# An eight-core network block: bias row, V bias, group sums, GpSimd rounding, minima, and the last head pair's values with tokens on partitions

**Profiler page.** How to read it: one execution, slowest core, us unless ns; L and a number is a source line. 1 busy time by engine, 2 the same in 40 slices (tenths; PEclk the granted TensorE clock), 3 DMA queues, 4 the chain that set the end, 5 groups by cost and what they waited for, 6 DMA issues and landing times.

```text
span 96.9 us, 1862 instructions; the slowest of 8 cores (95.5 to 96.9 us)
## 1 busy us (share of the span) xinstructions
PE 90.0 (93%) x665; PEld 77.5 (80%) x665; DVE 57.5 (59%) x195; ACT 46.6 (48%) x109; POOL 26.4 (27%) x52
## 2 busy tenths in 40 slices
PE   6699999989999985999999999999999999999980
PEld 3465888877654974868999998999999999898870
DVE  3303355359632395869375436765879798789830
ACT  0531101564454233624295558447787866750640
POOL 7570001999999993000000000023000000000000
PEclk9999999999999999999999999999999999999998
DMA  2989999970000000000000000000000000000001
GB/s 58 234 231 285 322 299 351 333 283 17 0 0 0 0 7 3 0 0 0 0 0 10 0 0 0 0 0 0 7 0 0 0 0 0 10 0 0 0 0 54
DMA packets 2234, 6.07 MB, mean 63 GB/s; under 512 B 401, under 2 KB 1202, under 8 KB 1970
## 3 DMA queue, kind: packets, MB, share of 16 engines
q1 hardware_dynamic: 1904, 5.77, 19.2%
q10 hardware_dynamic: 322, 0.19, 0.7%
HBM read 5.83 MB, written 0.13 MB: 61 GB/s over the span
## 4 chain that ended last, share of the span: by engine, by line
PE 82%; DVE 9%; DMA 3%; issue 2%; ACT 1%; DVEq 0%; ACTq 0%
PE PS L376 9%; PE PS L658 8%; PE PS L491 4%; PE PS L740 4%; PE PS L731 4%; PE PS L752 4%; DMA kqb<-dram_kqb 3%; PE PS L481 3%; PE PS L431 2%; PE PS L642 2%; PE PS L743 2%; PE PS L440 2%; PE PS L647 2%; PE PS L643 2%; PE PS L717 2%; PE PS L718 2%
## 5 line engine op out<-in xcount | busy, mean ns | idle before, releaser
L376 PE MATMUL PS<-zeros 128*128 128x128 f32 x104 | 15.4, 291 | 0.0
L376 PEld LDWEIGHTS PS<-zeros 128*128 128x128 f32 x104 | 13.9, 203 | 1.4 <-issue 1.3
L658 PE MATMUL PS<-w,hT 128*128 128x128 f32 x64 | 8.4, 278 | 0.0
L366 POOL TENSOR_TENSOR xs_hi<-xs,zeros 128x256 fp32r<-128x256 f32 x1 | 0.7, 726 | 27.5 <-DVE xs L1123 27.5
L658 PEld LDWEIGHTS PS<-w,hT 128*128 128x128 f32 x64 | 7.7, 191 | 0.5 <-issue 0.5
L1210 DVE SCALAR_TENSOR_TENSOR tok<-PS,comb,tok 128x128 f32<-128x128 f32 x16 | 4.9, 346 | 5.3 <-PE PS L658 5.3
L933 ACT ACTIVATE hT<-PS,in_b 128x256 f32<-128x256 f32 x16 | 6.6, 470 | 3.0 <-PE PS L658 2.9
L959 ACT ACTIVATE p<-PS,mn 128x256 f32<-128x256 f32 x16 | 6.7, 475 | 1.1 <-DVE mn L1231 0.6
L340 POOL TENSOR_TENSOR wfold<-wraw 128x1143 f32<-128x1143 f32 x3 | 6.3, 2086 | 0.0
L872 ACT ACTIVATE p<-PS 128x1024 f32<-128x1024 f32 x4 | 4.1, 1024 | 4.2 <-PE PS L481 4.2
L359 POOL TENSOR_TENSOR w_lo<-w,w_hi 128x256 fp32r<-128x256 f32 x8 | 5.9, 736 | 0.6
(11 more groups left out here) (265 smaller groups left out, 219.6 us busy)
## 6 DMA issues: line engine op xcount, KB each, us to landing
w<-dram_w SPq DMA_DIRECT2D x2, 1024.0 KB, 14.8
wraw<-dram_wv SPq DMA_DIRECT2D x1, 576.0 KB, 7.6
woT<-dram_wo SPq DMA_DIRECT2D x1, 576.0 KB, 9.0
wraw<-dram_wq SPq DMA_DIRECT2D x1, 576.0 KB, 9.8
wraw<-dram_wk SPq DMA_DIRECT2D x1, 576.0 KB, 11.6
wf1raw<-dram_wf SPq DMA_DIRECT2D x1, 256.0 KB, 15.0
wf<-dram_wf SPq DMA_DIRECT2D x1, 256.0 KB, 15.0
in_a<-dram_a SPq DMA_DIRECT2D x1, 208.0 KB, 3.1
```

The source lines that it names most:

```text
L376: pe.matmul(PS[:, bank, 0:P], zeros[:, 0:P], zeros[:, 0:P], start=True, stop=True)
L658: i = pe.matmul(PS[:, bank, at:at + C], hT[:, e % 2, hc, P * c:P * c + P], w2[:, e, hc, :], start=(hc == 0), stop=(hc == HC - 1))
```

**Timings so far.**

| what | before |
|---|---|
| device time, median of 3 (lowest to highest) | 98.72 us (98.63 to 98.95) |
| the profiled execution: its own time, and the span of the profile | 98.94 us, 96.9 us |
| busy share of TensorE, VectorE, ScalarE, GpSimd | 93%, 59%, 48%, 27% |
| chain that ended last, share by engine | TensorE 82%, VectorE 9%, DMA 3% |
| keep_clock (L376), share of the chain | 8.6% |
| first reader of the image's load (VectorE maximum, waiting for that DMA) starts at | 3.83 us |
| group norm, x1 written (L1035) to the q, k, v projections (L512) | 12.95 to 17.18 us |
| values(3), L491 x8 | 30.01 us, 0.99 us long |
| the last projection of L1 (L581) ends, the transposes of norm 2 (L588) start | 33.82 us, 37.51 us |
| L2 attention, scores (L606) start, outputs (L619) end | 39.37 us, 43.21 us |
| norm before the experts, transposes start | 45.86 us |
| norm before L3, VectorE's last normalised chunk ends, transposes start | 64.62 us, 65.07 us |

**Computes.**

```python
x = L0_conv(x)         # linear attention: softplus(Q), softplus(K), V = Wv x + bv, gated
x = L1_conv(x)         # below
t = to_tokens(x)
t = t + L2_attn(ln(t)) # below, one head of width 128
t = t + L2_ffn(ln(t))  # softmax router, top 2 of 8 experts, gelu
t = t + L3_attn(ln(t)) # 8 heads of width 128
t = t + L3_ffn(ln(t))  # Haar split, gelu MLP on the low band

def L1_conv(x):
    mean, var = xg.mean(-1), xg.var(-1)            # 32 groups of 4 channels, 256 tokens
    xn = (xg - mean) * rsqrt(var + 1e-5) * gamma + beta
    q, k, v = split(w_qkv @ xn + b_qkv)            # 8 heads of width 16
    attn = softmax(q.T @ k / 4)
    return x + w_proj @ (attn @ v) + b_proj

def L2_attn(x):
    att = softmax((x Wq.T + bq) @ (x Wk.T + bk).T)
    return att @ (x Wv.T + bv)
```

**Modification.**

- Bias row: kqb, 128 equal rows of 32 floats, becomes one row; VectorE first clears the tile, and ScalarE's DMA queue issues the load after that.
- V bias: the matmul that puts it in PSUM moves from after the last keep_clock of the group norm to ahead of it.
- Group sums: the mean comes from sums that accompany the write of x1 (accum_out), the variance from sums of (x1 - mean) * x1; the batch-statistics instructions and the matrix gdev go, and gamma is multiplied in early.
- GpSimd rounding: w1_hi and xs_hi are written by tensor_scalar, in place of tensor_tensor with zeros; the scaling of wf2 waits for norm 2 to be done.
- Minima: L2's scores are formed a second time with the operands swapped, the maxima are subtracted by a matmul with the identity, and the exponentials come out with keys on partitions, so the transposes and their copies go.
- Last head pair: its values are formed with the probabilities as weights, and so with tokens on partitions; each chunk of tokens is then divided, transposed and projected by itself. The third pair's values alone are copied and transposed.
- The counts of several keep_clock calls change.

```diff
-        gdev = sb("gdev", [P, P])
-        gnu, gy, gsc = sb("gnu", [P, 1]), sb("gy", [P, 1]), sb("gsc", [P, 1])
+        gtot, gnu, gsc = sb("gtot", [P, 1]), sb("gnu", [P, 1]), sb("gsc", [P, 1])
...
-            pool.tensor_tensor(gdev[:, :], ident, gmat, ALU.subtract).then_inc(gdev_ready, 1)
...
-                st.link(pool.tensor_tensor(w1_hi[:, e, :], w1[:, e, :], zeros[:, :], ALU.add))
+                st.link(pool.tensor_scalar(w1_hi[:, e, :], w1[:, e, :], 1.0, 0.0, ALU.mult, ALU.add))
                 pool.tensor_tensor(w1_lo[:, e, :], w1[:, e, :], w1_hi[:, e, :].bitcast(F32), ALU.subtract).then_inc(w1_split, 1)
+            pool.wait_ge(norm_done[0], NCH)
             pool.wait_ge(loaded["wf2"], 16)
             pool.tensor_scalar(wf2h[:, :, :], wf2[:, :, :], 0.5, 0.0, ALU.mult, ALU.add)
             pool.tensor_scalar(fb2h[:, :], bcol(B_FB2), 0.5, 0.0, ALU.mult, ALU.add).then_inc(wf2_scaled, 1)
...
-            st.link(pool.tensor_tensor(xs_hi[:, :, :].rearrange("p c f -> p (c f)"), flat, zeros[:, :], ALU.add))
+            st.link(pool.tensor_scalar(xs_hi[:, :, :].rearrange("p c f -> p (c f)"), flat, 1.0, 0.0, ALU.mult, ALU.add))
...
-            keep_clock(5, GN_BANK)
-
-            pe.wait_ge(gdev_ready, 1)
-            pe.wait_ge(mean_done, 1)
-            pe.matmul(PS[:, GN_BANK, 0:1], gdev[:, :], mv[:, GN, 0, 0:1], start=True, stop=True).then_inc(gdev_mean_ready, 1)
-            pe.matmul(PS[:, GMEAN_BANK, 0:1], gmat, mv[:, GN, 0, 0:1], start=True, stop=True).then_inc(gmean_ready, 1)
-            keep_clock(1, V_BANK)
+            keep_clock(4, GN_BANK)
+
+            pe.wait_ge(x1_done, 1)
+            pe.matmul(PS[:, GMEAN_BANK, 0:1], gmat, gtot[:, :], start=True, stop=True).then_inc(gmean_ready, 1)
+            keep_clock(3, W0T_BANK)
             pe.wait_ge(gnu_done, 1)
             for bank in GVAR_BANK:
                 pe.matmul(PS[:, bank, 1:2], gmat, gnu[:, :], start=True, stop=True).then_inc(gvar_ready, 1)
-            keep_clock(6, V_BANK)
+            pe.wait_ge(loaded["row"], 16)
+            pe.matmul(PS[:, V_BANK, 0:NCH * C], ones[0:1, :], row[:, R_BV1:R_BV1 + C].unsqueeze(1).to_broadcast([1, NCH, C]),
+                      start=True, stop=False)
+            keep_clock(5, W0T_BANK)
...
-            def to_tokens(g):
-                pe.wait_ge((u1_dve, u1_act)[g], 1)
-                for c in range(NCH):
-                    i = pe.transpose(PS[:, UT_BANK[g], P * c:P * c + P], u_s[:, g, P * c:P * c + P], ident)
+            def to_tokens(g, n):
+                pe.wait_ge(u1_done, g + 1)
+                for c in range(NCH):
+                    i = pe.transpose(PS[:, UT1_BANK[c] if g else UT_BANK, P * c:P * c + n], u_s[0:n, g, P * c:P * c + P], ident[0:n, 0:n])
                 i.then_inc(ut_ready, 1)
+            def token_values(c):
+
+                for i in range(2):
+                    at = P * c + 32 * (2 + i)
+                    for k in range(NCH):
+                        m = pe.matmul(PS[:, UT1_BANK[c], at:at + 32], p1[:, 1, i, k, P * c:P * c + P], v_s[:, k, 2 * (PAIRS - 1) + i, :],
+                                      start=(k == 0), stop=(k == NCH - 1))
+                return m
+
+            def from_tokens(c):
+                pe.wait_ge(atok_done, c + 2)
+                pe.transpose(PS[:, AT_BANK[c], 0:P], a_tok[:, c, :, :, :].rearrange("p g j e -> p (g j e)"), ident).then_inc(at_ready, 1)
+
+            def project(c):
+                pe.wait_ge((at_act, at_dve)[c], 1)
+                pe.matmul(PS[:, TOK_BANK[c], 0:C], at_s[:, P * c:P * c + P], wproj[:, :], start=False, stop=True).then_inc(tok_ready, 1)
+
             def residual(c):
                 pe.matmul(PS[:, TOK_BANK[c], 0:C], x1b[:, P * c:P * c + P], ident, start=True, stop=False)
-            pe.wait_ge(loaded["row"], 16)
-            pe.matmul(PS[:, V_BANK, 0:NCH * C], ones[0:1, :], row[:, R_BV1:R_BV1 + C].unsqueeze(1).to_broadcast([1, NCH, C]),
-                      start=True, stop=False)
...
             values(2)
-            to_tokens(0)
-            values(3)
-            pe.wait_ge(x1b_done, 1)
-            residual(0)
-            residual(1)
-            to_tokens(1)
+            to_tokens(0, P)
+            pe.wait_ge(exp1_done, PAIRS)
+            token_values(0)
+            to_tokens(1, SLOT)
+            token_values(1).then_inc(ut_ready, 1)
...
+            from_tokens(0)
+            pe.wait_ge(x1b_done, 1)
+            residual(0)
+            residual(1)
+            pe.wait_ge(loaded["wproj"], 16)
+            project(0)
+            from_tokens(1)
             pe.wait_ge(fold_done, 3)
             pe.wait_ge(loaded["wo"], 16)
             fold_out(L2HEAD, PS[:, A8_BANK, C:2 * C])
             pe.matmul(PS[:, A8_BANK, 0:C], wfold[0][:, L2HEAD, :], wfold[1][:, L2HEAD, :], start=True, stop=True).then_inc(a8_ready, 1)
-            pe.wait_ge(atok_done, 1)
-            fold_scores((0, 1))
-            pe.wait_ge(atok_done, 2)
-            for c in range(NCH):
-                pe.transpose(PS[:, AT_BANK[c], 0:P], a_tok[:, c, :, :, :].rearrange("p g j e -> p (g j e)"), ident).then_inc(at_ready, 1)
-            fold_scores((2, 3))
-            pe.wait_ge(loaded["wproj"], 16)
-            for c in range(NCH):
-                pe.wait_ge((at_act, at_dve)[c], 1)
-                pe.matmul(PS[:, TOK_BANK[c], 0:C], at_s[:, P * c:P * c + P], wproj[:, :], start=False, stop=True).then_inc(tok_ready, 1)
+            project(1)
+            fold_scores((0, 1, 2, 3))
...
-            keep_clock(5, Q2_BANK)
+            keep_clock(3, Q2_BANK)
...
             pe.wait_ge(q2_done, 1)
-            for c in range(NCH):
+            pe.wait_ge(tok_copied, 2)
+
+            def queries(c):
                 pe.matmul(PS[:, S2_BANK[c], 0:T], q2[:, P * c:P * c + P], x2[:, :], start=True, stop=True).then_inc(s2_ready, 1)
-            pe.wait_ge(tok_copied, 2)
-            keep_clock(3, PT2_BANK[0])
+            def keys(c):
+                for k in range(NCH):
+                    pe.matmul(PS[:, ST2_BANK[c], P * k:P * k + P], x2[:, P * k:P * k + P], q2[:, P * c:P * c + P], start=(k == 0), stop=False)
+
+            def over_max(c):
+                pe.wait_ge(max2_done, c + 1)
+                pe.matmul(PS[:, ST2_BANK[c], 0:T], mx2[:, c:c + 1].to_broadcast([P, P]),
+                          ident_r[:, :].unsqueeze(1).to_broadcast([P, NCH, P]), start=False, stop=True).then_inc(st2_ready, 1)
+
+            queries(0)
+            keys(0)
+            queries(1)
+            over_max(0)
+            keys(1)
+            over_max(1)
+            keep_clock(1, Q2_BANK)
+            pe.wait_ge(xm2_done, 1)
             for c in range(NCH):
                 pe.wait_ge(exp2_done, c + 1)
                 for k in range(NCH):
-                    i = pe.transpose(PS[:, PT2_BANK[c], P * k:P * k + P], p2[:, c, P * k:P * k + P], ident)
-                i.then_inc(pt2_ready, 1)
-            pe.wait_ge(xm2_done, 1)
-            for c in range(NCH):
-                pe.wait_ge(pt2_copied[c], 1)
-                for k in range(NCH):
-                    i = pe.matmul(PS[:, OUT2_BANK[c], 0:C + 1], pt2[:, k, P * c:P * c + P], xm2[:, k, :], start=(k == 0), stop=(k == NCH - 1))
+                    i = pe.matmul(PS[:, OUT2_BANK[c], 0:C + 1], p2[:, c, k, :], xm2[:, k, :], start=(k == 0), stop=(k == NCH - 1))
...
-            keep_clock(3, CTX3_BANK[0])
+            keep_clock(1, CTX3_BANK[0])
...
-            act.dma_start(kqb[:, :], d["kqb"]).then_inc(loaded["kqb"], 16)
+            act.wait_ge(kqb_blank, 1)
+            act.dma_start(kqb[0:1, :], d["kqb"]).then_inc(loaded["kqb"], 16)
...
-            act.wait_ge(pv1_ready, PAIRS)
-            act.copy(u_s[:, 1, :], PS[:, U1_BANK[1], 0:T]).then_inc(u1_act, 1)
+            act.wait_ge(at_ready, 1)
+            act.copy(at_s[:, 0:P], PS[:, AT_BANK[0], 0:P]).then_inc(at_act, 1)
             act.wait_ge(a8_ready, 1)
             act.mul(a8[:, :], PS[:, A8_BANK, 0:C], -1.0).then_inc(a8_done, 1)
-            act.wait_ge(at_ready, 1)
-            act.copy(at_s[:, 0:P], PS[:, AT_BANK[0], 0:P]).then_inc(at_act, 1)
...
-                act.wait_ge(min2_done, c + 1)
-                act.activation(p2[:, c, :], PS[:, S2_BANK[c], 0:T], ACT.Exp, scale=-1.0, bias=mn2[:, c:c + 1]).then_inc(exp2_done, 1)
-
-            act.wait_ge(pt2_ready, 1)
-            act.copy(pt2[:, :, 0:P], PS[:, PT2_BANK[0], 0:T].rearrange("p (k t) -> p k t", k=NCH)).then_inc(pt2_copied[0], 1)
...
+            dve.memset(kqb[:, :], 0.0).then_inc(kqb_blank, 1)
...
-            dve.scalar_tensor_tensor(x1[:, :], PS[:, W0T_BANK, 0:T], gg[:, :], x_in, ALU.mult, ALU.add).then_inc(x1_done, 1)
+            dve.scalar_tensor_tensor(x1[:, :], PS[:, W0T_BANK, 0:T], gg[:, :], x_in, ALU.mult, ALU.add,
+                                     accum_out=gtot[:, :]).then_inc(x1_done, 1)
             dve.wait_ge(x1_done, 1)
-            st.link(dve.bn_stats(stat[:, GN, 0, :], x1[:, :]))
```

(73 more changed lines are left out.)

**Predicted.** TensorE was taken to carry the chain almost throughout, mostly waiting or filling with zeros where the change acts. 0.9 + 0.65 + 0.25 + 1.2 + 0.15 + 0.15 = 3.3 us off 98.72 gave 95.4; forecast 95.5 us, range 94.8 to 96.6.

**Outcome.** The edit saved 1.5% of the run time.

| what | before | after |
|---|---|---|
| device time, executions | 98.83 us median (98.63 to 98.95, 4) | 98.1 us median (96.81 to 99.07, 4) |
| ratio to before | | 0.9845, interval 0.9804 to 0.9886 |
| profiled execution: its own time, span of its slowest core | 98.94 us, 96.9 us | 96.81 us, 94.8 us |
| spans of its 8 cores | 95.5 to 96.9 us | 92.4 to 94.8 us |

By the ratio the change makes the kernel 1.6% faster; in 98.72 us that is 1.5 us, to about 97.2 us. The ratio leaves out the two longest of the four executions (98.50 and 99.07 us), as each is more than 1.5% above the shortest, which is why the plain median lies higher. The forecast was 95.5 us, at the lowest 94.8 and at the highest 96.6.

The account below looks back on a forecast made before the run.

Parts of the forecast that it names:

- first step: Start of the kernel: with one bias row to load, two matmuls can end soon after the image lands; 0.9 us off.
- Group norm and V bias: Group norm: the V bias matmul, moved ahead, hides, and shorter sums free it a place; 0.65 us off in all.
- L1's tail: End of L1: sixteen small instructions cost TensorE 0.8 us more, but copy and transposes go and chunks proceed separately; 0.25 us off.
- Norm 2: Second norm: VectorE runs free of GpSimd, norm ready 1.5 us earlier, less folded scores and keep_clock; 1.2 us off.
- L2 and the norm before L3: L2: transposes and copies go, second scores and maximum matmul come in; norm before L3: shorter keep_clock; 0.15 us off each.
- The terms after the start: Group norm 0.65, end of L1 0.25, second norm 1.2, L2 0.15, norm before L3 0.15 us off; experts and L3 stay TensorE bound.

**Why the prediction was right or wrong.**

The prediction had the direction right and the size wrong: it forecast 3.3 us off 98.72 us and 1.5 us came. The main cause is its first step. It took 0.9 us off the start, because the bias row's load, which had ended at 4.01 us, would be shorter, and TensorE could go on as soon as the image was there (3.83 us). It put the cost of the same edit for the loads behind that row at nothing. In fact the next load of that queue, the 159 KB of shared constants, came too late for TensorE: 8.1 us on the slowest core and not 5.3 us.

- **The start: predicted 0.9 us gained; on the slowest core of the best execution 0.2 us was lost.** The step looked only at the load that the chain of waits named. TensorE's first matmul on the image did move, from 4.8 to 4.2 us in the mean of eight cores. But the edit also makes ScalarE's DMA queue wait for VectorE to clear the tile, and the next load on that queue, the constants, is issued at 1.43 us and no longer at 1.18 us. The 576 KB weights are issued from the other queue at 1.64 us in both. The constants then took 3.8 to 6.7 us to land and no longer 3.4 to 5.4 us, on the slowest core until 8.1 us, when TensorE had been idle for 1.8 us; and it then ran at half clock from about 9 to 12 us. The margin shrank from both sides, as TensorE, with a faster start, also came to the constants sooner: at 6.4 to 7.4 us on the six cores that did not wait, against 7.5 to 8.0 us before.
- **What shows it.** With the bias row's part alone the kernel before becomes slower, 100.17 us against 98.74 us (ratio 1.0152, interval 1.0113 to 1.019). The whole change without this part takes 96.12 us, with the single row but without the wait 95.97 us, and with the wait but with the constants issued right behind the image 95.90 us. So the wait of a quarter of a microsecond takes away about 1.1 us of the change's gain (0.9845 less 0.973 of 98.7 us), and it does so through the constants alone.
- **How large this loss is, is less sure than its cause.** The 1.1 us rest on two of the four executions of the change, 96.81 and 97.70 us. In the other two, 98.50 and 99.07 us, four cores and then two, on both dies, have a mean granted clock of 0.982 or 0.965. The same lowered mean stands on the core that waited longest in the 96.81 us execution (0.982) and in the kernel with the bias row's part alone (0.965). No core goes below 0.996 in the 20 executions of the five kernels whose constants were issued by 1.3 us. So these two executions too are probably the price of the late constants; with all four the median is 98.1 us, and the loss about 2.1 us.
- **How the constants come late.** They are 128 packets of 1272 bytes. On the slowest core 99 of them had ended by 4.5 us and the last at 7.6 us; on the next latest, 121 by 4.5 us and the last at 7.2 us. It is the last packets that are late and not the whole load, while from 4.5 to 7.5 us 58 to 140 KB of the other queue's packets start in every half microsecond (slowest core). That these hold them up is likely; the traces don't show which packet waited for which. Nor is it the same in every execution of every core: issued at 1.18 us the constants landed at 4.3 to 7.2 us (mean 5.7 us, 32 core records), at 1.43 to 1.48 us at 5.0 to 8.8 us (mean 6.5 us, 16 core records), and the time is that of the slowest of eight.
- **The clock at the start: not in the prediction.** Every core begins at half rate and comes to the full rate at its own time. The first two weight loads of zeros, at 3.3 to 5.2 us, take 0.50 to 0.55 us on all cores, and such a pair takes 0.30 us later. Four of them take 0.93 us ahead of the full rate, as they do later where 0.50 is granted, and 0.52 us at the full rate. In the 60 core records (of 64) that have an entry, the granted clock is first recorded, with 1.00, at 4.4 to 13.4 us. With the single row and no wait all eight cores started alike, and x1 (the end of the first layer) still came at 10.7 us where the clock was first recorded at 7.5 us and at 11.9 us where this was at 10.5 us. A late load can cost this clock too. One core that had become fast and then waited 2.9 us came back at 0.50 and stayed there until past 14 us; two that had not become fast got the full rate only at 13.2 and 13.4 us. Another that waited 1.6 us kept its rate. The Trainium skill, "TensorE: Matmul & The Clock Gate", Part 1, says that the default state is the throttled one and that activity releases it; these traces agree, with 0.93 us for the four loads ahead of the full rate and 0.50 granted behind the idle stretch of 2.9 us.
- **Group norm and V bias: predicted 0.65 us, measured 0.7 us.** From x1 to the projections of q, k and v it is 3.9 us, was 4.65 us. The trace fits the reasons that were given: the V bias matmul now runs at 14.9 to 15.6 us, 0.7 us before VectorE is done with xn, the normalised input of the projections, and VectorE's own way from x1 to xn takes 3.6 us and no longer 4.1 us. No run undid either of the two, so their shares are read from the traces alone.
- **L1's tail: predicted 0.25 us gained, measured a loss of 0.2 us.** The step counted 0.8 us more work on TensorE and set against it a copy and transposes that would go. The work is 1.0 us more (2.08 us for the sixteen narrow matmuls, 1.06 us for the eight that they replace), and the copy and the transposes gave back less than that. From x1 to norm 2's transposes it is 23.1 us with this part and 22.9 us without it, all else equal: 0.1 us lies ahead of the end of the statistics and 0.1 us behind it. Which of the chunk-wise steps weighs most was not isolated. The times themselves can't tell the two apart (ratio 0.972 without the part, interval 0.9686 to 0.9754, against 0.9742, 0.9709 to 0.9774).
- **Norm 2: predicted 1.2 us, measured 1.4 us.** The reading of the profile was right: two one-column steps of VectorE took 1.25 us because GpSimd was at work beside them, and take 0.34 us without it. With GpSimd's rounding and scaling put back alone they take 1.26 us again, the subtractions ahead of them 1.02 us and not 0.48 us, and the kernel 1.45 us more. The first of the two steps ends at 35.98 us, as GpSimd's subtraction does (35.97 us), and the second at 36.56 us, together with the scaling of wf2. The Trainium skill, "SBUF — State Buffer", Who interferes with whom, states that a VectorE instruction with two SBUF inputs contends with a GpSimd one that reads SBUF, and that the port pair that they share is an exclusive lock. The trace agrees: a step of one column lasts 0.68 and 0.66 us beside GpSimd's 0.78 and 0.62 us, and 0.21 us alone. Which of GpSimd's two edits brings how much was not separated.
- **L2 and the norm before L3: predicted 0.15 us each, measured 0.2 and 0.25 us.** In L2 the second set of scores and the maximum matmul take nearly all the time that the transposes and copies had. Ahead of L3 the filler (keep_clock) had held TensorE until 64.80 us, when VectorE's last chunk had been ready since 64.62 us; with less filler the load for the transposes starts at 62.84 us, and the last chunk is ready at 62.91 us. Both are read from the traces alone.
- **The price of what was missed.** The terms after the start add up to 2.4 us predicted and 2.3 us measured. That they agree so well is in part luck: the tail was put 0.45 us too high, and the other terms together about as much too low. With the start mended the change reached 95.9 us, within the range that had been given. The forecast failed because an edit of one load was costed without asking what else that queue had to issue.

**What to carry to other kernels.**

When a load is made to wait for something, look at the loads behind it in the same queue: here 0.25 us of delay came with a landing of the constants that was 0.8 us later in the mean and 1.6 us later at the latest, and it was not the edited load that hurt. On several cores compare the start of each with the time of each: the slowest decides, so an edit that helps most cores and hurts one can be a loss. VectorE's small steps on the critical path should find GpSimd idle; moving 0.6 us of GpSimd's work behind a norm and shortening the rest brought 1.4 us. A spread that only one version of a kernel shows, as 96.81 to 99.07 us here against 95.92 to 96.32 us without the wait, belongs to that version.

**What the runs showed of the hardware that was not expected.**

```profile
6.00:8.00 2.00, 2.00 (x9) 1.32 (x10) 0.84 (x4) 0.54 (x2) 0.67 (x3) 1.00 0.99 277
8.00:10.00 2.00, 2.00 (x10) 1.63 (x8) 0.34 (x1) 0.00 (x0) 0.00 (x0) 1.00 0.98 293
```

These are core 0's windows with the constants ahead of the weights; the eighth figure, 1.00, is the granted clock. The later fall behind an idle stretch is recorded, as 0.50. So a mean clock of 1.000 over the span doesn't say that a core was never at half rate: two cores that were until past 13 us show it.
